# Feed-forward up products of a graph kernel made for two blocks at once, in two halves

**Profile.** The page is one execution under the profiler, slowest core; times in us unless marked ns, Lnnn a source line. Parts: engine busy times, 40 slices in busy tenths (PEclk is TensorE's granted clock), DMA queues, the critical chain, the costliest instruction groups (busy, mean ns, idle before and its releaser), DMA issues.

```text
span 2169.2 us, 25059 instructions
## 1 busy us (share of the span) xinstructions
PE 1726.7 (80%) x8680; PEld 1464.6 (68%) x8680; DVE 778.0 (36%) x1714; ACT 699.8 (32%) x1341; POOL 1555.3 (72%) x1743
## 2 busy tenths in 40 slices
PE   1578888878988888888888887888888789888792
PEld 0366676767767776766676776677777677777671
DVE  6433333333333333333333333323333333333337
ACT  5323333323233333332323333333332233242240
POOL 3777777777777777777777777777777777777730
PEclk9899999999999999999999999999999999999995
DMA  8543433343344344343333334433334333333426
GB/s 322 152 115 113 117 114 114 114 114 114 112 118 116 112 117 115 112 117 113 114 115 115 116 112 117 115 113 117 114 112 117 114 115 115 114 114 114 117 79 213
DMA packets 119957, 265.50 MB, mean 122 GB/s; under 512 B 30197, under 2 KB 65764, under 8 KB 119832
## 3 DMA queue, kind: packets, MB, share of 16 engines
q0 software_dynamic: 79024, 219.70, 35.0%
q1 hardware_dynamic: 40808, 44.18, 6.3%
HBM read 244.52 MB, written 19.25 MB: 122 GB/s over the span
## 4 chain that ended last, share of the span: by engine, by line
POOL 62%; issue 20%; PE 9%; DMA 3%; DVE 3%; ACT 1%; POOLq 0%; DVEq 0%; ACTq 0%
POOL messages L414 62%; PE bank L652 4%; DMA messages<-normed_table,gather_rows 3%; PE bank L680 3%; PE bank L709 2%; DVE acc L1079 1%; ACT messages L485 1%; DMA messages<-in_x 0%; PE bank L662 0%; PE bank L699 0%; DVE routing L1039 0%; DVE routing L1041 0%; PE bank L682 0%; DVE hidden L764 0%; PE bank L740 0%
## 5 line engine op out<-in xcount | busy, mean ns | idle before, releaser
L414 POOL DMA_INDIRECT messages<-normed_table,gather_rows x1614 | 1535.2, 951 | 518.4 <-issue 481.0
L652 PE MATMUL bank<-messages,onehot 128*128 128x256 f32 x3228 | 849.6, 401 | 345.1 <-DMA messages<-normed_table,gather_rows 334.0
L652 PEld LDWEIGHTS bank<-messages,onehot 128*128 128x128 f32 x3228 | 592.5, 197 | 462.6 <-DMA messages<-normed_table,gather_rows 195.0
L936 DVE SCALAR_TENSOR_TENSOR sums<-bank,regular,sums 128x256 f32 x538 | 260.2, 484 | 1284.8 <-PE bank L662 1272.0
L516 ACT ACTIVATE stage<-bank 128x256 f32<-128x256 f32 x538 | 206.1, 383 | 1371.0 <-PE bank L652 1370.7
L680 PE MATMUL bank<-rel_sb,closed 128*128 128x256 f32 x1568 | 354.9, 379 | 2.3 <-ACT closed L522 2.3
L680 PEld LDWEIGHTS bank<-rel_sb,closed 128*128 128x128 f32 x1568 | 297.5, 190 | 44.2 <-ACT closed L522 3.9
L857 DVE TENSOR_TENSOR onehot<-bank,keys 128x768 f32<-128x768 f32 x269 | 254.7, 947 | 7.4 <-ACT acc L558 7.4
L662 PE MATMUL bank<-ident,stage 128*128 128x128 f32 x1076 | 210.1, 278 | 0.5 <-ACT stage L516 0.5
L699 PEld LDWEIGHTS bank<-normed_t,w_sb 128*128 128x128 f32 x1568 | 199.6, 206 | 4.8 <-ACT normed_t L543 0.7
L709 PE MATMUL bank<-w_sb,hidden 128*128 128x256 f32 x784 | 201.5, 414 | 0.6 <-ACT hidden L551 0.4
(11 more groups left out here) (142 smaller groups left out, 516.7 us busy)
## 6 DMA issues: line engine op xcount, KB each, us to landing
messages<-normed_table,gather_rows POOLq DMA_INDIRECT x1614, 2.8
normed_x<-normed_table SPq DMA_DIRECT2D x49, 128.0 KB, 2.3
residual<-resid SPq DMA_DIRECT2D x49, 128.0 KB, 1.8
x_block<-in_x SPq DMA_DIRECT2D x48, 128.0 KB
node_out<-acc SPq DMA_DIRECT2D x12, 512.0 KB
messages<-in_x POOLq DMA_DIRECT2D x6, 896.0 KB, 11.5
normed_table<-messages SPq DMA_DIRECT2D x6, 896.0 KB, 7.7
messages<-residual SPq DMA_DIRECT2D x6, 896.0 KB, 11.7
```

Source lines behind the costliest of these rows:

```text
L414: pool.indirect_dma_start(messages[0:EP, g % RING, j * D:(j + 1) * D], None, table, bass.IndirectOffsetOnAxis(ap=gather_rows[0:EP, g, j:j ...
L652: last = nc.tensor.matmul(banks[g % STAGES][:, 0:D], onehot[0:EP, g % SLOTS, j, :], messages[0:EP, slot, j * D:(j + 1) * D], start=(j == 0 ...
L936: V.scalar_tensor_tensor(sums[:, :, to], banks[TURNS[g % 2]][:, 0:D].rearrange("p (n m) -> p n m", m=W), regular[:, 0:1], sums[:, :, to], ...
```

**Old kernel.**

- median of three runs: 2171.5 us
- profiled execution, its own time: 2170.85 us
- its span in the trace: 2169.2 us
- PE (TensorE products) busy: 1726.7 us, 80%
- PEld (TensorE weight loads) busy: 1464.6 us, 68%
- DVE (VectorE) busy: 778.0 us, 36%
- ACT (ScalarE) busy: 699.8 us, 32%
- POOL (GpSimd) busy: 1555.3 us, 72%
- chain that ended last: POOL 62%, issue 20%, PE 9%, DMA 3%, DVE 3%

**Computes.**

```python
def _L0_gnn_ref(edge_index, x, edge_type, weight, h_bias, loop_weight):
    src, dst = (edge_index[0], edge_index[1])
    hx = jnp.einsum('ni,rio->rno', x, weight)
    msg = hx[edge_type, src]
    agg = jax.ops.segment_sum(msg, dst, num_segments=num_nodes)
    node_repr = agg * jnp.asarray(ALPHA, x.dtype) ** 0.5
    node_repr = node_repr + h_bias
    loop_message = x @ loop_weight
    return node_repr + loop_message * jnp.asarray(1.0 - ALPHA, x.dtype) ** 0.5

def _L0_ffn_ref(x, attention_mask, wr, br, w1, b1, w2, b2):
    weights = (jnp.einsum('bsd,do->bso', x, wr) + br)[..., 0]
    k = max(1, int(CAPACITY * s))
    kk = k - 1 if k > 1 else 1
    _, idx = jax.lax.top_k(weights, k)
    sel_idx = idx[:, :kk]
    sel = jnp.take_along_axis(x, sel_idx[:, :, None], axis=1)
    h = jax.nn.gelu(jnp.einsum('bkd,dh->bkh', sel, w1) + b1)
    y = jnp.einsum('bkh,hd->bkd', h, w2) + b2
    y = y * jnp.take_along_axis(weights, sel_idx, axis=1)[..., None]
    return jnp.zeros_like(x).at[batch_idx, sel_idx].set(y) + x

x = x + _L0_gnn_ref(edge_index, _layernorm(x, axis=-1), edge_type_8, ...)
x = x + _L0_ffn_ref(_layernorm(x, axis=-1)[None], ...)[0]
```

**Patch.** Two blocks (2u and 2u+1) now share their up products: each weight tile is multiplied with 256 columns (two blocks of nodes) in place of 128. Their eight chunks are made in two halves of four, since the three banks hold no more; the second half waits for the gelu of the first. Both second products follow when both halves are through. The ticks of these steps count from the close of the odd block. The last block stays alone, its two halves standing before the first and the third round of the selection. The waits on `onehot_ready` and `sum_taken` move from TensorE's queue to ScalarE's staging of the group sums, and TensorE's waits for weights move from before the loop to the first use.

```diff
@@ -66,8 +66,9 @@
     OPEN = P + W
     WAIT_CLEAR = 3
     LOOP, LOOP_TAKE, CLOSE, CLEAR, RELATION, ENTER, DEVIATE, NORM = -1, 0, 1, 2, 2, 4, 5, 6
-    TURN, TURN_TAKE, UP, GELU, DOWN, LEAVE = 7, 8, 9, 10, 12, 13
-    TICKS = NG + LAG + LEAVE
+    TURN, TURN_TAKE = 7, 8
+    UP, GELU, DOWN, LEAVE = (10, 12), (11, 13), (14, 16), (16, 18)
+    TICKS = NG + LAG + LEAVE[1]
 
     def closing_group(b):
...
@@ -80,7 +81,8 @@
     closes = [closing_group(b) for b in range(NB)]
     closed_at = {g: b for b, g in enumerate(closes)}
     closing = {g + LAG: b for b, g in enumerate(closes)}
-    assert len(closing) == NB and NG % 2 == 0 and all(closes[b] + LEAVE < closes[b + 2] for b in range(NB - 2))
+    closing_two = {tick: b // 2 for tick, b in closing.items() if b % 2 == 1}
+    assert len(closing) == NB and NG % 2 == 0 and all(closes[b] + LEAVE[1] < closes[b + 2] + UP[0] for b in range(NB - 2))
     SELECTED = max(1, int(0.5 * N)) - 1
     SCALE = 0.7071067811865476
     EPS = 1e-5
...
@@ -112,7 +114,7 @@
         sums = sb("sums", [P, KR, 2 * OPEN])
         closed = sb("closed", [P, KR, P])
         onehot = sb("onehot", [P, SLOTS, J, P])
-        hidden = sb("hidden", [P, HC, P])
+        hidden = sb("hidden", [P, HC, 2 * P])
 
         flat = acc[:, :, :].rearrange("p b d -> p (b d)")
         def edge_area(k):
...
@@ -145,7 +147,7 @@
         bad = sb("bad", [P, 1])
         violations = sb("violations", [1, 1])
         normed = sb("normed", [P, D])
-        normed_t = sb("normed_t", [P, KC, P])
+        normed_t = sb("normed_t", [P, KC, 2 * P])
         x1 = sb("x1", [P, D])
         stats = sb("stats", [P, 6])
         moments = sb("moments", [P, 2])
...
@@ -190,9 +192,9 @@
         gmin, gspan = (early(GT) for _ in range(2))
 
 
-        routing = sb("routing", [P, 15 * NB + P + 4 * 15 + 6 + 9 * NB + NB + 1])
+        routing = sb("routing", [P, P + 4 * 15 + 6 + 9 * NB + NB + 1])
         rt = areas(routing)
-        compared = rt(15 * NB).rearrange("p (d b) -> p d b", d=15)
+        compared = onehot[:, :, :, :].rearrange("p u j c -> p (u j c)")[:, 0:15 * NB].rearrange("p (d b) -> p d b", d=15)
         before = rt(P)
         pick_counts, digits, candidates, reached = (rt(15) for _ in range(4))
         above_count, floor_, passed, quota, real, pad_key = (rt(1) for _ in range(6))
...
@@ -512,6 +514,10 @@
 
             def stage_group(g):
 
+                if g >= 2:
+                    act.wait_ge(sum_taken, g - 1)
+                if g % 2 == 0:
+                    act.wait_ge(onehot_ready, min(g + LAG, NG - 1) // 2 + 1)
                 act.wait_ge(summed, g + 1)
                 nc.scalar.activation(stage[:, g % STAGES, :], banks[g % STAGES][:, 0:D], ACT.Copy).then_inc(staged, 1)
...
@@ -539,19 +545,20 @@
 
             def ffn_turn_take(b):
                 act.wait_ge(ffn_turned, b + 2)
-                act.wait_ge(ffn_up, b + 1)
-                nc.scalar.activation(normed_t[:, :, :].rearrange("p k n -> p (k n)"), banks[4][:, 0:D],
+                act.wait_ge(ffn_up, 2 * (b // 2) + 1)
+                nc.scalar.activation(normed_t[:, :, b % 2 * P:(b % 2 + 1) * P], banks[4][:, 0:D].rearrange("p (k n) -> p k n", k=KC),
                                      ACT.Copy).then_inc(ffn_norm_t, 1)
 
-            def ffn_activate(b, half):
+            def ffn_activate(u, half):
+                width = min(2, NB - 2 * u) * P
+                act.wait_ge(ffn_up, 2 * u + half + 2)
                 if half == 0:
-                    act.wait_ge(ffn_up, b + 2)
-                    act.wait_ge(ffn_down, b + 1)
-                for m in range(half * HC // 2, (half + 1) * HC // 2):
-                    last = nc.scalar.activation(hidden[:, m, :], banks[5 + m // 4][:, m % 4 * P:(m % 4 + 1) * P],
-                                                ACT.Gelu_apprx_tanh, bias=b1_col[:, m:m + 1])
-                if half == 1:
-                    last.then_inc(ffn_gelu, 1)
+                    act.wait_ge(ffn_down, 2 * u + 1)
+                for m in range(HC // 2):
+                    last = nc.scalar.activation(hidden[:, half * HC // 2 + m, 0:width],
+                                                banks[5 + m // 2][:, m % 2 * 2 * P:m % 2 * 2 * P + width],
+                                                ACT.Gelu_apprx_tanh, bias=b1_col[:, half * HC // 2 + m:half * HC // 2 + m + 1])
+                last.then_inc(ffn_gelu, 1)
 
             act.wait_ge(small_in, 16 * 5)
             act.wait_ge(tables_ready, 1)
...
@@ -571,8 +578,11 @@
                 if g - LOOP_TAKE in closing:
                     loop_take(closing[g - LOOP_TAKE])
                 for half in range(2):
-                    if g - GELU - half in closing:
-                        ffn_activate(closing[g - GELU - half], half)
+                    if (g - GELU[half]) in closing_two:
+                        ffn_activate(closing_two[g - GELU[half]], half)
+
+            for half in range(2):
+                ffn_activate(NB // 2, half)
 
         @block.tensor
         def _(pe):
...
@@ -645,8 +655,8 @@
             def sum_group(g):
 
                 slot = g % RING
-                if g % 2 == 0:
-                    pe.wait_ge(onehot_ready, g // 2 + 1)
+                if g == 0:
+                    pe.wait_ge(onehot_ready, 1)
                 pe.wait_ge(gathered[slot], 16 * J * (g // RING + 1))
                 for j in range(J):
                     last = nc.tensor.matmul(banks[g % STAGES][:, 0:D], onehot[0:EP, g % SLOTS, j, :],
...
@@ -655,8 +665,6 @@
 
             def turn_group(g):
 
-                if g >= 2:
-                    pe.wait_ge(sum_taken, g - 1)
                 pe.wait_ge(staged, g + 1)
                 for k in range(KC):
                     last = nc.tensor.transpose(banks[TURNS[g % 2]][:, k * P:(k + 1) * P],
...
@@ -673,6 +681,9 @@
 
             def relation_products(b, k):
 
+                if b == 0 and k == 0:
+                    pe.wait_ge(rel_in, 16 * KC)
+                    pe.wait_ge(loop_in, 16)
                 if k == 0:
                     pe.wait_ge(closed_ready, b + 1)
                     pe.wait_ge(loop_t_ready, b + 1)
...
@@ -690,30 +701,32 @@
                     last = nc.tensor.transpose(banks[4][:, k * P:(k + 1) * P], normed[:, k * P:(k + 1) * P], ident[:, :])
                 last.then_inc(ffn_turned, 1)
 
-            def ffn_first(b, first=0, past=HC):
-                if first == 0:
-                    pe.wait_ge(ffn_norm_t, b + 2)
-                    pe.wait_ge(ffn_done, 2 * b + 1)
-                for m in range(first, past):
+            def ffn_first(u, half):
+                width = min(2, NB - 2 * u) * P
+                if u == 0 and half == 0:
+                    pe.wait_ge(ffn_w_in, 32)
+                if half == 0:
+                    pe.wait_ge(ffn_norm_t, min(2 * u + 2, NB) + 1)
+                    pe.wait_ge(ffn_done, 4 * u + 1)
+                else:
+                    pe.wait_ge(ffn_gelu, 2 * u + 2)
+                for m in range(HC // 2):
+                    at = (half * HC // 2 + m) * P
                     for k in range(KC):
-                        last = nc.tensor.matmul(banks[5 + m // 4][:, m % 4 * P:(m % 4 + 1) * P],
-                                                w1_sb[:, k, m * P:(m + 1) * P], normed_t[:, k, :],
+                        last = nc.tensor.matmul(banks[5 + m // 2][:, m % 2 * 2 * P:m % 2 * 2 * P + width],
+                                                w1_sb[:, k, at:at + P], normed_t[:, k, 0:width],
                                                 start=(k == 0), stop=(k == KC - 1))
-                if past == HC:
-                    last.then_inc(ffn_up, 1)
+                last.then_inc(ffn_up, 1)
 
             def ffn_second(b, first=0, past=HC):
                 if first == 0:
-                    pe.wait_ge(ffn_gelu, b + 2)
+                    pe.wait_ge(ffn_gelu, 2 * (b // 2) + 3)
                 for m in range(first, past):
-                    last = nc.tensor.matmul(banks[5][:, 0:D], hidden[:, m, :], w2_sb[:, m, :],
+                    last = nc.tensor.matmul(banks[5 + b % 2][:, 0:D], hidden[:, m, b % 2 * P:(b % 2 + 1) * P], w2_sb[:, m, :],
                                             start=(m == 0), stop=(m == HC - 1))
                 if past == HC:
                     last.then_inc(ffn_down, 1)
 
-            pe.wait_ge(rel_in, 16 * KC)
-            pe.wait_ge(ffn_w_in, 32)
-            pe.wait_ge(loop_in, 16)
             for g in range(TICKS):
                 if LAG <= g < NG + LAG:
                     turn_group(g - LAG)
...
@@ -726,14 +739,16 @@
                     ffn_turn(closing[g - TURN])
                 if g - LOOP in closing:
                     loop_turn(closing[g - LOOP])
-                if closing.get(g - UP, NB - 1) < NB - 1:
-                    ffn_first(closing[g - UP])
-                if closing.get(g - DOWN, NB - 1) < NB - 1:
-                    ffn_second(closing[g - DOWN])
```

(21 more changed lines are left out.)

**Forecast.** The prediction took GpSimd's gathers to bound the middle and work behind the last sum to decide the end: 3.6 + 3.6 + 1.6 + 0.4 - 1.9 = 7.3 us more, giving 2178.8 us, range 2174.5 to 2182.5.

**Effect.** Run time stayed within half a per cent, up by 0.36%.

The changed kernel takes 2178.88 us (median of 8 runs, 2177.21 to 2180.22), the kernel before 2171.15 us (8 runs, 2169.69 to 2172.14): 7.7 us more, a ratio of 1.0036 with a 95% interval of 1.0025 to 1.0047. The execution that was profiled took 2176.11 us, a little less than all the timed ones, with a span of 2174.4 us.

The account below looks back on a forecast made before the run.

Parts of the forecast that it names:

- The middle gives nothing back: Long middle, paced by GpSimd's 1,614 gathers at about 1.25 us each: TensorE work saved or regrouped there buys nothing.
- Second up half and one more second product: Behind the last sum: blocks 46 and 47's second up half and block 46's second product add 3.62 us each on TensorE.
- The gelu between them: At the end, the second gelu half stands between these TensorE products; four activations of 256 columns add an estimated 1.6 us.
- Transpose +0.4: At the end, the last block's transpose adds 0.4 us.
- normalization hidden -1.9: Before the selection, normalization now hides under the second products, giving back 1.9 us.
- The two small terms that were left to cancel: Near the end: an earlier last close may gain some 0.6 us, the last block's moved up half may cost as much.
- The half of the last block before the third count: In the selection: the last block's up half placed before the third count may cost some 0.6 us.
- The earlier close: Around the last gather: less TensorE work just before it may let the last close start some 0.6 us earlier.
- The rival that TensorE's traffic slows the gathers: In the middle, lighter traffic returns 5 ns per gather, 8 us, ending at about 2171; chance of within 0.2%: 0.13.

**Why the prediction was right.**

The main cause is that the change puts about 7 us of feed-forward work of blocks 46 and 47 behind the last gathered group, where nothing hides it. With those two blocks alone made one by one again, and the other 23 pairs kept, the kernel took 2171.09 us against 2170.04 us for the kernel before, timed beside it. With only those two as a pair it took 2175.79 us, 5.75 us more than that kernel before. From the end of the relation products to the start of the selection the three traces without this pair show 6.25 to 6.27 us, the four with it 13.34 or 13.35 us: 7.1 us more each time.

The whole change measured 2178.88 us and the forecast was 2178.8 us. That they agree within 0.1 us is in part luck. The forecast added 7.3 us to 2171.5 us; the measured difference is 7.7 us, over a kernel before at 2171.15 us.

- **The middle gives nothing back.** The step was that 1,614 gathers at 951 ns and a gap of 0.30 us pace the middle, and TensorE work saved there is worth nothing. It held: the mean gather stayed at 951 ns while TensorE was busy 10.3 us less and ScalarE 87.6 us less, and from where the gathers resume near 56 us to the last one it took 2025.2 us against 2025.6 before. Its other side was shown directly: with the up products of 42 blocks made twice, 153 us more of TensorE's rows, the kernel took 8.2 us more than before, where the change without them took 7.7 us more.
- **Second up half and one more second product: +3.62 and +3.62.** Both are in the timeline behind the relation products, at 3.62 us and (from 2105.01 to 2108.57) 3.56 us. That such a product counts at full length there was shown by making block 46's twice: 16.80 us from the relation products to the selection instead of 13.34, and 10.9 us above the kernel before instead of 7.7.
- **The gelu between them: +1.6.** TensorE stands idle 1.66 us for it; the four activations of 256 columns take 1.57 us. The Trainium skill's "ScalarE: Activation LUTs", section "What ACT_TABLE_LOAD costs", gives 280 ns + 0.833 ns per column for an activation with a bias pointer, with 93 ns of overlap back to back; by that page an estimate of 4 x 0.40 = 1.6 us, and the trace agrees with 1.57 us.
- **Transpose +0.4, normalization hidden -1.9.** The transpose measured 0.22 us on TensorE's line. The normalization is off the path: before, the selection began 1.88 us after VectorE had left block 47; after, it begins as the leave ends. From the end of the relation products to the selection the timelines give 2108.55 - 2102.29 = 6.26 us before and 2113.24 - 2099.90 = 13.34 us after, 7.1 more, where the forecast's terms for this stretch add up to 7.3. The difference is mostly the transpose.
- **The two small terms that were left to cancel.** The half of the last block before the third count was priced at about +0.6. It measured 0.60 us between the kernel before and the changed one, and moving it one round forward took exactly this away (35.95 to 35.34 us); over all traces it is 0.3 to 0.6 us. The earlier close was thought to give back some 0.6 us. From the last gather to the first relation product the two traces show 11.31 us before and 11.14 after, 0.2 us, but this stretch wanders from 10.8 to 13.4 us over the eight traces, so its size stays open. In the changed kernel's trace a lower clock took part of the gain away: TensorE had less to do just then and fell idle (3.06 us, from 2079.4), and the sum that ended the idle time took 2.93 us where the same sum takes 1.46 at full clock. The last sum had to stand behind it: it began 4.80 us after the start of the last gather, where before it began after 4.51 us, as soon as its rows had landed.
- **The rival that TensorE's traffic slows the gathers** fell: with 153 us more of products the mean gather was 952 ns, with fewer 951.

So 6.8 us from the last gather to the selection and 0.6 us in the selection make 7.4 of the 7.7 us measured. Two things stay open. The kernel with blocks 46 and 47 one by one still took 1.05 us more than before, with an interval (0.9998 to 1.0017) that allows for nothing at all as well as for 3.7 us; and the one with only that pair stayed 2 us short of the whole change. The spread of the runs can hold both. One thing that could cost something at the end is a wait that was moved to ScalarE: in the trace with the two blocks one by one, the staging of the last group waited 2.25 us for VectorE's previous addition, and the relation products began 12.75 us after the last gather instead of 11.31. With only the waits moved, the median of ten runs was 0.3 us above the kernel before, within the noise.

**What to carry to other kernels.**

Before changing how work is batched in a pipeline, ask which engine paces it, and look separately at the last items: work of the pacing engine's partners is free while it runs, as long as it fits into their idle time, and costs its full length once it has stopped. Batching two items delays the first of them until the second is there, so the last batch falls behind the end of the stream; keeping the last few items unbatched kept the lighter middle here at about 1 us above the old time instead of 7.7. A busy share of 80% says nothing on this: up halves of 3.62 us made twice in the middle cost nothing that the runs could tell, and one product of that size made twice at the end cost 3.2 us by the medians and 3.5 us in the trace.

**What the runs showed of the hardware that was not expected.**

TensorE's clock followed its load enough that part of the extra work paid for itself. With the up products of 42 blocks made twice, these rows rose by 153.3 us, but TensorE's busy time by only 104.4 (1716.4 to 1820.8): the mean granted clock rose from 0.946 to 0.957 (0.957 to 0.960 in its three runs, 0.942 to 0.948 in ten of the changed kernel), and the group sums, the same 3,228 products, fell from 857.9 to 827.6 us (404 to 394 ns each). The reverse is in the trace of the changed kernel, in stretches around the last groups (us, busy of each engine, PEclk, DMA share, GB/s):

```profile
2080.00:2082.48 2.48, 0.00 (x0) 0.00 (x0) 1.95 (x7) 0.00 (x0) 1.47 (x2) 0.97 0.60 147
2082.40:2085.40 3.00, 2.92 (x7) 2.27 (x8) 0.00 (x0) 0.00 (x0) 0.00 (x0) 0.50 0.47 89
```

After 3.06 us without work TensorE was granted half its clock (0.50, the 1.2 GHz level of 2.4), and six products took 2.93 us instead of 1.46. The same is in five other traces behind waits of 2.56 to 3.20 us for gathered rows, where six products took 1.72 to 2.93 us. In the selection the clock fell too, to 0.50 from 2122 to 2140 us in this trace; the last block's half took 3.76 us before the third count, and 2.03 us before the second, where that trace shows a granted clock of 1.00 (2119 to 2122 us). The Trainium skill's "TensorE: Matmul & The Clock Gate", section "Part 1: The HAM clock gate", says that the idle state is the halved clock and that activity releases it; the trace agrees, with 0.50 behind the idle time and 0.99 from 2085.4 to 2118 us, when TensorE was busy again. Being less busy is thus no pure gain for an engine that soon must be fast.

The single executions also wander at the end: from the last gather to the selection the profiled ones took 25.60 us before but 26.95 and 27.58 us in the two kernels that keep the old end with the moved waits (blocks 46 and 47 one by one; only the waits moved). All of the difference lies ahead of the relation products. In the first of them ScalarE's staging of the last group waited 2.25 us for VectorE's sum, which is one of the moved waits. In the second the last sum began 5.70 us after the last gather, where before it was 4.51 us, and TensorE's products behind it ran below full clock (1.72 us for the six of the sum).
